# Mixture-of-experts block in float32: expert tiles of 512, 256 and 128 rows in place of 256 and 128, expert loops unrolled

## What was changed

There are now 29 tiles: 10 "quads" (Q) of 512 rows, 12 "wholes" (W) of 256 and 7 "singles" (S) of 128, for the same 71 blocks of rows. They run in the fixed order W W, seven times S Q, Q Q Q, and ten W. The routing computes more bases for it (three regions of slots in place of two). A quad uses two PSUM banks for each hidden chunk, `bank_h` 0 and 1, then 2 and 3, then 0 and 1 again, and puts its four output rows into `bank_h[3]`, `bank_h[2]` and `bank_o`. Its down stage transposes all 4 or (ahead of a single) 5 blocks of rows of the next tiles. The loops over expert tiles are unrolled on all engines, gathers go block by block, and the staging copy of the gather's indices is gone.

```diff
-WHOLE = 2 * TOKENS // TS
-SINGLE = HALVES - 2 * WHOLE
-XT = WHOLE + SINGLE
+ROWS = {"Q": 4, "W": 2, "S": 1}
+QUADS = (2 * TOKENS // P - 3 * E) // 4
+SINGLES = E - 1
+WHOLES = (HALVES - 4 * QUADS - SINGLES) // 2
+TAIL = WHOLES - 2
+KINDS = "WW" + "SQ" * SINGLES + "Q" * (QUADS - SINGLES) + "W" * TAIL
+XT = len(KINDS)
...
+        def turned_early(i):
+            if i + 1 == XT:
+                return []
+            if KINDS[i + 1] != "S":
+                return list(range(ROW0[i + 1], ROW0[i + 1] + ROWS[KINDS[i + 1]]))
+            return list(range(ROW0[i + 1], ROW0[i + 1] + (5 if KINDS[i] == "Q" else 3)))
...
 # GpSimd
-            def gather_rows(i, u, block, blocks=2):
-                at_least(pool, ex.t_done, 2 * i - 2)
-                nc.gpsimd.tensor_copy(idx_stage[:, 2 * u:2 * u + blocks], token_of[:, bass.ds(block, blocks)])
-                pool.drain()
...
+            def gather_row(row):
+                at_least(pool, ex.t_done, row - 3)
+                pool.indirect_dma_start(rows[:, row % 4, :], None, xf_dram,
+                                        bass.IndirectOffsetOnAxis(token_of[:, HALF_OF[row]:HALF_OF[row] + 1].bitcast(U32), 0),
+                                        ).then_inc(ex.rows_loaded[row % 4], 16)
...
 # TensorE
+            def transpose_row(row, ks=range(KC)):
                 if 0 in ks:
-                    at_least(pe, f.x_lo, n + r - 1)
+                    pe.wait_ge(ex.rows_loaded[row % 4], 16 * (row // 4 + 1))
+                    at_least(pe, ex.x_lo, row - 1)
                 for k in ks:
+                    m = pe.transpose(bank_t[row % 2][:, k * P:(k + 1) * P], rows[:, row % 4, k * P:(k + 1) * P], ident)
...
+            def expert_down(i):
+                u, n = i % 2, ROWS[KINDS[i]]
+                small, todo = turning(turned_early(i))     # one transpose of 128 behind each pass
                 pe.wait_ge(ex.w_lo, RESTS * (i + 1))
...
+                at_least(pe, ex.o_kept, ROW0[i])
+                for ats in ((0, 1), (2,)):
+                    pe.wait_ge(ex.h_lo, 3 * i + ats[-1] + 1)
+                    for r in range(n):
...
+                        for at in ats:
...
+                            m = product(row_bank(i, r)[:, :], (h_hi[0:fn, j, c], h_lo[0:fn, j, c]),
+                                        (wp_hi[0:fn, w], wp_lo[0:fn, w]), at == 0, at == 2, small)
...
+            def single_and_quad(i):
+                single_up(i)
+                pe.wait_ge(ex.x_lo, ROW0[i + 2])
                 for k in range(KC):
                     pe.wait_ge(ex.w_lo, RESTS * (i + 1) + k + 1)
+                    up_slice(i + 1, 0, 0, k)
                     if k == 0:
+                        single_transpose(i)
+                pe.wait_ge(ex.w_lo, RESTS * (i + 1) + KC + 1)
+                for k in range(KC):
+                    m = up_slice(i + 1, 0, 1, k)
+                m.then_inc(ex.h_full, 1)
                 single_down(i)
+                for at in range(1, 3):
+                    up_chunk(i + 1, at)
+                expert_down(i + 1)
...
 # VectorE, behind the last hidden chunk (the same order in single_and_quad)
+            def tile_step(i, first=False):
+                u, single = (i + 1) % 2, KINDS[i + 1] == "S"
...
+                    if not first:
+                        expert_hidden(i, at)
+                for row in turned_early(i):
+                    rest_row(row)
+                split_w(i + 1, u, (6,))
```

More of the change, by code:

```diff
@@ L67 @@
 HALVES = 2 * TOKENS // P + E - 1
-WHOLE = 2 * TOKENS // TS
-SINGLE = HALVES - 2 * WHOLE
-XT = WHOLE + SINGLE
[L72 to L82, removed]
+ROWS = {"Q": 4, "W": 2, "S": 1}
[5 more added lines that the diff above has]
+XT = len(KINDS)
+HALF0, ROW0, PAIR0 = [], [], []
+_next = {"Q": 0, "W": 4 * QUADS, "S": 4 * QUADS + 2 * WHOLES}
+_row = _pair = 0
+for _kind in KINDS:
+    HALF0.append(_next[_kind])
+    ROW0.append(_row)
+    PAIR0.append(_pair)
+    _next[_kind] += ROWS[_kind]
+    _row += ROWS[_kind]
+    _pair += (ROWS[_kind] + 1) // 2
+assert _row == HALVES and [_next[_k] for _k in "QWS"] == [4 * QUADS, 4 * QUADS + 2 * WHOLES, HALVES]
+XPAIRS = _pair
+KEYS = [HALF0[_i] + ROWS[KINDS[_i]] - 1 for _i in range(XT)]
+HALF_OF = [HALF0[_i] + _r for _i in range(XT) for _r in range(ROWS[KINDS[_i]])]
+TILE_OF = [_i for _i in range(XT) for _r in range(ROWS[KINDS[_i]])]
+ORDER = (0, 1, 2)
 CHOICES = 2 * TILES
@@ L176, in build_program, with single_x, row_x, turned @@
         ex_x = [x[:, 0:KC * TS].rearrange("p (k t) -> p k t", k=KC) for x in x_flat]
-        one_x = [x[:, KC * TS:KC * (TS + P)].rearrange("p (k t) -> p k t", k=KC) for x in x_flat]
-        ex_x_hi, ex_x_lo = ex_x
-        one_x_hi, one_x_lo = one_x
+        one_x = [h[:, 3:5, P:P + 2 * P] for h in (h_hi, h_lo)]
+        def single_x(part, k):
+            return one_x[part][:, k // 2, k % 2 * P:(k % 2 + 1) * P]
+        def row_x(part, row):
+            i = TILE_OF[row]
+            r = row - ROW0[i]
+            if KINDS[i] == "S":
+                return one_x[part]
+            return ((x_hi, x_lo) if KINDS[i] == "Q" else ex_x)[part][:, :, r * P:(r + 1) * P]
+        def turned(row):
+            return bank_t[row % 2][:, :].rearrange("p (k t) -> p k t", k=2 if KINDS[TILE_OF[row]] == "S" else KC)
+        def tile_x(part, i):
+            return (x_hi, x_lo)[part][:, :, :] if KINDS[i] == "Q" else ex_x[part]
+        def row_bank(i, r):
+            return ([bank_h[3], bank_h[2]] + bank_o)[r] if KINDS[i] == "Q" else bank_o[r]
+        def y_row(row):
+            i = TILE_OF[row]
+            r = row - ROW0[i]
+            return (PAIR0[i] + r // 2) % 2, r % 2
+        def up_banks(i, at):
+            if KINDS[i] == "Q":
+                return bank_h[2 * (at % 2)][:, :], bank_h[2 * (at % 2) + 1][:, :]
+            bank = bank_h[ORDER[at]]
+            return bank[:, 0:TS], bank[:, TS:2 * TS]
+        def hidden_at(i, at):
+            return slice(at % 2 * BN, (at % 2 + 1) * BN) if KINDS[i] == "Q" else slice(at * TS, (at + 1) * TS)
+        def u_folded(i):
+            return picked_flat[:, 0:BN] if KINDS[i] == "Q" else h_sb[:, 3 * TS:4 * TS]
+        def turned_early(i):
[4 more added lines that the diff above has]
+            return list(range(ROW0[i + 1], ROW0[i + 1] + (5 if KINDS[i] == "Q" else 3)))
+        def turned_late(i):
+            return list(range(turned_early(i - 1)[-1] + 1, ROW0[i + 2]))
         w_slot = [w_early[:, q * SLOT:(q + 1) * SLOT] for q in range(3)] + [
@@ L322, in __init__ @@
                 self.w_lo = sem(f"{n}_w_lo")
-                self.rows_loaded = [sem(f"{n}_rows{i}") for i in range(1 if n == "s0" else 2)]
+                self.rows_loaded = [sem(f"{n}_rows{i}") for i in range(1 if n == "s0" else 4)]
                 self.x_hi = sem(f"{n}_x_hi")
@@ L593, in whole_step @@
[L593 to L619, removed]
+            def store_rows(i):
+                for r in range(0, ROWS[KINDS[i]], 2):
+                    n = min(2, ROWS[KINDS[i]])
+                    at, u = (HALF0[i] + r) * P, (PAIR0[i] + r // 2) % 2
+                    sp.wait_ge(ex.o_kept, ROW0[i] + r + n)
+                    sp.dma_start(slot_dram[at:at + n * P, :].rearrange("(r p) c -> p r c", p=P),
+                                 res[:, 2 * u:2 * u + n, :]).then_inc(y_stored[u], 16)
@@ new lines, in next_load @@
+            def next_load(i):
+                sp.wait_ge(ex.w_lo, RESTS * (i + 1))
+                load_expert(i + 2, i % 2)
+            i = 0
+            while i < XT - 2:
+                if i == XT - 7:
+                    sp.wait_ge(shared[0].x_lo, BLOCKS - 1)
+                merged = KINDS[i] == "S"
+                for t in range(i, i + 1 + merged):
+                    next_load(t)
+                for t in range(i, i + 1 + merged):
+                    store_rows(t)
+                i += 1 + merged
+                if i - 1 in (XT - 6, XT - 5):
+                    load_late_x(0, i - 1 - XT + 6)
@@ L768, in _ @@
             pool.wait_ge(routing_done, 1)
-            def gather_rows(i, u, block, blocks=2):
-                at_least(pool, ex.t_done, 2 * i - 2)
-                nc.gpsimd.tensor_copy(idx_stage[:, 2 * u:2 * u + blocks], token_of[:, bass.ds(block, blocks)])
-                pool.drain()
[L775 to L792, removed]
+            def gather_row(row):
[3 more added lines that the diff above has]
+                                        ).then_inc(ex.rows_loaded[row % 4], 16)
+            for row in range(HALVES):
+                gather_row(row)
             def gather_slots(t):
@@ L800, in gather_slots @@
                                             ).then_inc(picked_in[u], 16)
-            pool.wait_ge(ex.rows_loaded[0], 32 * ((XT + 1) // 2) - 16 * SINGLE)
-            pool.wait_ge(ex.t_done, 2 * XT)
+            for u in range(4):
+                pool.wait_ge(ex.rows_loaded[u], 16 * ((HALVES + 3 - u) // 4))
+            pool.wait_ge(ex.t_done, HALVES)
             pool.wait_ge(ex.h_lo, 3 * XT)
```

(176 more changed lines are left out.)

305 lines of the change are left out of this document (128 added, 177 removed).

## What the kernel has to compute

```python
w = weights[subjects]
xf = einsum('bct,bcd->bdt', x, w).reshape(4096, 512)
probs = softmax(xf @ gate_w.T)
top_p, top_i = top_k(probs, 2)
h_e = silu(xf @ expert_fc1[e].T) * (xf @ expert_fc2[e].T)      # 352 wide
y = sum over the two chosen e of top_p * (h_e @ expert_proj[e].T)
shared = silu(xf @ shared_fc1.T) * (xf @ shared_fc2.T) @ shared_proj.T
out = x + y + sigmoid(xf @ shared_gate_w.T) * shared
```

## Where the time went without the edit

| | before |
|---|---|
| median of 3 runs | 1264.39 us (1263.92 to 1264.74) |
| profiled execution: its own time / its span | 1266.89 / 1264.9 us |
| TensorE (PE) busy | 1238.2 us, 98% |
| VectorE (DVE) busy | 874.9 us, 69% |
| ScalarE (ACT) busy | 513.4 us, 41% |
| GpSimd (POOL) busy | 300.2 us, 24% |
| stretch 458 to 880 us (expert tiles): PE busy | 413.6 of 422 us |
| chain that ended last | PE 85%, DVE 6%, DMA 5% |
| mean granted TensorE clock | 0.999 |

### One profiled run, no edit

The page is one execution under the profiler, slowest core; times in us unless marked ns, Lnnn a source line. Parts: engine busy times, 40 slices in busy tenths (PEclk is TensorE's granted clock), DMA queues, the critical chain, the costliest instruction groups (busy, mean ns, idle before and its releaser), DMA issues.

```text
span 1264.9 us, 20218 instructions
## 1 busy us (share of the span) xinstructions
PE 1238.2 (98%) x6878; PEld 1061.7 (84%) x6878; DVE 874.9 (69%) x1485; ACT 513.4 (41%) x885; POOL 300.2 (24%) x395
## 2 busy tenths in 40 slices
PE   7999999999999999999999999999999999999998
PEld 5888888888888989889889889989777887887887
DVE  5544554459654787787787887778678778778675
ACT  4232232221011666666666666666413214213211
POOL 3167874000001122222222222110231130030110
PEclk9999999999999999999999999999999999999999
DMA  9488877212215678678687686775796785875842
GB/s 311 131 287 299 290 308 258 86 40 100 100 52 193 226 270 285 219 276 281 221 277 269 230 287 219 272 288 174 273 333 196 271 259 169 288 251 176 287 136 101
DMA packets 110670, 284.29 MB, mean 225 GB/s; under 512 B 11570, under 2 KB 11698, under 8 KB 104850
## 3 DMA queue, kind: packets, MB, share of 16 engines
q1 hardware_dynamic: 73410, 186.51, 41.0%
q0 software_dynamic: 13872, 54.27, 13.7%
q10 hardware_dynamic: 23328, 42.74, 10.2%
HBM read 217.16 MB, written 66.32 MB: 224 GB/s over the span
## 4 chain that ended last, share of the span: by engine, by line
PE 85%; DVE 6%; DMA 5%; issue 2%; ACT 2%; SPq 1%; DVEq 0%; ACTq 0%
PE bank_h L887 38%; PE bank_o L887 25%; PE bank_h L1157 8%; PE bank_t L1157 6%; PE bank_h L1027 2%; DMA x_hi<-late_up 2%; PE bank_t L877 2%; PE bank_t L887 2%; DMA rawp<-ewp 2%; PE bank_t L828 1%; DVE w_lo L1776 1%; PE bank_o L838 1%; DVE x_lo L1663 1%; DMA rawp<-swp 1%; DVE rawp L1886 0%
## 5 line engine op out<-in xcount | busy, mean ns | idle before, releaser
L887 PE MATMUL bank_h<-x_hi,w_hi 128*128 128x256 f32 (+1 forms) x968 | 315.0, 325 | 8.0 <-DVE x_lo L1663 8.0
L887 PE MATMUL bank_h<-x_hi,w_lo 128*128 128x256 f32 (+1 forms) x968 | 308.1, 318 | 0.0
L887 PE MATMUL bank_h<-x_lo,w_hi 128*128 128x256 f32 (+1 forms) x968 | 307.8, 318 | 0.0
L887 PE MATMUL bank_o<-wp_hi,h_hi 128*128 128x512 f32 (+1 forms) x502 | 205.0, 408 | 1.1 <-DVE h_lo L1657 1.1
L887 PE MATMUL bank_o<-wp_lo,h_hi 128*128 128x512 f32 (+1 forms) x502 | 203.9, 406 | 0.0
L887 PEld LDWEIGHTS bank_h<-x_hi,w_hi 128*128 128x128 f32 x968 | 184.7, 191 | 22.6 <-issue 10.7
L887 PE MATMUL bank_o<-wp_hi,h_lo 128*128 128x512 f32 (+1 forms) x502 | 202.8, 404 | 0.0
L887 PEld LDWEIGHTS bank_h<-x_hi,w_lo 128*128 128x128 f32 x968 | 184.6, 191 | 12.6
L887 PEld LDWEIGHTS bank_h<-x_lo,w_hi 128*128 128x128 f32 x968 | 184.9, 191 | 10.9
L1776 DVE TENSOR_TENSOR w_lo<-raw,w_hi 128x640 fp32r<-128x640 f32 (+1 forms) x156 | 123.9, 830 | 49.4 <-ACT w_hi L1219 49.4
L773 POOL COPY idx_stage<-token_of 128x2 int32 (+3 forms) x39 | 20.0, 512 | 486.7 <-PE bank_t L877 312.4
(11 more groups left out here) (247 smaller groups left out, 2303.1 us busy)
## 6 DMA issues: line engine op xcount, KB each, us to landing
raw<-ew SPq DMA_DIRECT2D x39, 1408.0 KB
rawp<-ewp SPq DMA_DIRECT2D x39, 512.0 KB
w_early<-late_up ACTq DMA_DIRECT2D x69, 256.0 KB
slot_rows<-res SPq DMA_DIRECT2D x32, 512.0 KB, 4.8
x_hi<-late_up ACTq DMA_DIRECT2D x46, 256.0 KB, 4.0
x_lo<-late_up ACTq DMA_DIRECT2D x46, 256.0 KB
xt_in<-xf_transposed SPq DMA_DIRECT2D x11, 1024.0 KB, 7.8
late_up<-raw POOLq DMA_DIRECT2D x6, 1792.0 KB, 9.2
```

Source lines behind the costliest of these rows:

```text
L887: mm = pe.matmul(dst, a, m, start=(first and i == 0), stop=(last and i == 2))
```

## A guess before measuring

TensorE, busy for 98% of the span, was taken to bound the expert tiles, so only its passes and waits count. The terms summed as 1264.4 - 9 - 6.5 + 21 + 3 + 1 = 1274 us, range 1265 to 1282.

## Timing with the edit

The kernel now needs 1.5% more time.

| | before | after |
|---|---|---|
| median | 1264.20 us (1263.92 to 1264.74, 4 runs) | 1283.59 us (1281.37 to 1286.81, 4 runs) |
| ratio | | 1.015, 95% interval 1.0135 to 1.0165 |
| span of the profiled execution | 1264.9 us | 1285.0 us |
| PE busy | 1238.2 us (98%) | 1239.5 us (96%) |
| VectorE / ScalarE busy | 874.9 / 513.4 us | 815.4 / 464.3 us |

The kernel is slower by 19.4 us, although every engine but TensorE has less to do. PE was as busy as before, in a span longer by 20.1 us.

What follows compares the result with a forecast made beforehand.

Steps and rivals of the forecast that it cites:

- the third block must wait for the low split of the first: Quad's down stage: TensorE stalls 2.3 us at the third transposed block in nine quads, plus 21 us.
- the sum: Whole kernel: 1264.4 - 9 - 6.5 + 21 + 3 + 1 = 1274 us; chance of slower 0.79.
- routing, plus 1 us: Routing part: more routing arithmetic adds 1 us.
- 9 us won by longer passes: Quad's up passes: 68 replace 136 short ones, 0.9 us a quad, times ten makes 9 us saved.
- 6.5 us won at the singles: Start of each single: the wait, 7.8 us in seven, nearly goes as rows are turned early; 6.5 us saved.
- 3 us lost where a single meets its quad: Between single and quad: the turn of the hidden rows waits some 0.4 us, seven times, plus 3 us.
- The other road of the forecast: Quad's down stage: third transpose not held by the first block's low split, no stall, about 1252 us; chance of faster 0.14.

## Review

### Why the direction was right and the size wrong

In the down stage of a quad, the tile of 512 rows, the blocks of rows of the next tiles are transposed into two PSUM banks by turns, so the third block needs the bank of the first back.

The main cause of the measured loss is the wait of TensorE at the third transposed block of nine quads, 2.2 us each, together with the half clock that these waits bring. With the third block turned later, and two of the five blocks ahead of a single moved into the single, the kernel took 1256.9 us in place of 1283.6. The waits were gone and the granted clock stayed at 1.00 among the tiles. With only those two blocks moved it took 1283.6 us, so it is the later third block that helps.

**Forecast: slower, since the third block must wait for the low split of the first, which VectorE has behind the folded hidden chunk. Right.** The forecast was 2.3 us in nine quads, 21 us; the trace has nine waits of 2.21 to 2.23 us idle, 20 us, and about 2.4 us each, 21 us, from start to start. The way to read it was to follow one bank from its writer to its reader through the in-order queue of VectorE: the split that frees the bank ends 5.2 us into the stage, as the forecast's own terms add up to (it wrote 5.3). Two controls hold it: with a pause of half the length the waits were 1.1 us and the kernel took 1267.8 us, and with fewer blocks turned but no pause the waits and the time (1283.6 us) stayed.

**Forecast: 1274 us, range 1265 to 1282. Too low; the step that failed is the sum, which priced a wait at its own length only and the clock behind it at nothing. The term for the routing, below, was too small as well.**
**Forecast: routing, plus 1 us. Too small.** TensorE waits 4.3 us there for two hidden chunks that VectorE computes behind the longer arithmetic (11.6 us ahead of the first in place of 8.0, 6.7 ahead of the second in place of 5.4), and the half clock behind the longer wait adds about 1.5. The kernel before had no wait in that stretch, with TensorE busy for 110.0 of 110 us, and that does not say how late VectorE may be. With the arithmetic spread out the kernel took 1256.2 us beside 1256.9, and 3.3 us of waits stood at other points, so no run isolates this term.

**Forecast: 9 us won by longer passes. Borne out.** From quad to quad the changed kernel takes 27.92 us (698.37 to 726.29 in its timeline), and 25.5 us without the wait at the third block; two tiles of 256 rows took 26.44 before (799.22 to 825.66). That is 0.9 us a quad, ten times. With the third block turned later the distance is 25.86 us (699.51 to 725.37), so there some 0.3 us of it is given back at each quad that follows a quad.

**Forecast: 6.5 us won at the singles, 3 us lost where a single meets its quad.** The seven waits at a single's start, 7.8 us, are gone, and one of 0.7 us has come ahead of the first single. The loss where the hidden rows of a single are turned is half of the forecast. It does not show as idle time of TensorE, but from start to start: 0.45 us from the last pass of 512 columns to the first of these transposes, where 0.23 is the rule, so 0.2 us seven times, 1.6 us.

**How the miss adds up.** The forecast was a rise of 9.5 us; the spans of the profiled executions show 20.1. Ahead of the tile list, the stretch from the first expert tile to the last, it was 1 against 8.1 us, within it 8.5 against 11.5, and 0.5 behind it. In the list four falls of the clock, 6.0 us, had no term; half of that was hidden, since the singles came out better than forecast. The other road of the forecast, no wait at the third block, was put at about 1252 us (its terms make 1252.9). The kernel with that wait taken out took 1256.9 us, 4.0 more. The waits in the routing and the half clock behind them, 4.8 us more than their term, are of that size.

**What the parts are worth.** With the new code and no quads the kernel took 1277.4 us, 13 us more than before; with quads and no wait at the third block 1256.9; with both 1283.6. So the waits with their clock cost 27 us. The quads win some 20 us over the same code without them, but that code turns the hidden rows of a single worse than the kernel before (0.68 us from the last pass to the first transpose against 0.12), so the 20 us are not all won by passes. In the traces the tile list is 26.4 us shorter without the waits (452.4 against 478.8): 19.9 us of idle time, or 21.4 from start to start, 6.0 of clock, and about 1 us the other way, most of it at the last three quads. The spans of these two executions differ by more, 30.1 us, because the profiled execution of the changed kernel was the slowest of its four. Of the other 3.7 us, 1.7 lie ahead of the list and 2.0 behind it, where waits for DMA sum to 2.5 us against 0.9. The 13 us close only in part: 5.0 ahead of the tile list, 3.4 in it and 0.8 behind it. How much of them belongs to the unrolled list, the gathers or the routing was not taken apart.

### What to carry to other kernels

When a stage is made longer, count again how many times it uses each of its small buffers: two PSUM banks were enough for two transposed blocks, and with four or five the first bank is wanted back inside the same stage, behind whatever the in-order engine that frees it has in hand. A use that can come later is cheap to move: putting the third block ten passes later took 27 us off here. And a wait of the engine that sets the time should be priced with the clock behind it, from a run with and a run without.

### What was not expected of the hardware

```profile
478.30 0.27 PE L910 MATMUL bank_t<-cst,rows 128*128 128x128 f32 x1
478.33 0.48 PE L931 MATMUL bank_h<-wp_lo,h_hi 128*128 128x512 f32 x1
478.65 0.37 PE L910 MATMUL bank_t<-cst,rows 128*128 128x128 f32 x1
478.68 0.77 PE L931 MATMUL bank_h<-wp_hi,h_lo 128*128 128x512 f32 x1
479.25 0.41 PE L910 MATMUL bank_t<-cst,rows 128*128 128x128 f32 x1
479.32 0.77 PE L931 MATMUL bank_o<-wp_hi,h_hi 128*128 128x512 f32 x1
```

In the busy share such a stretch looks perfect, 3.40 of 3.40 us; only the granted clock and the distance between starts show it.
